# Attention with row maxima: pairing two heads' score matmuls, and maxima tiles of two heads with 512 keys

**Trace summary.** One profiled execution on the slowest core, in us unless ns is written; L12 is line 12 of the kernel. 1 busy time (PEld: TensorE's weight loads), 2 busy tenths in 40 slices (PEclk: granted clock), 3 DMA queues, 4 the chain that ended last, 5 costly groups with the idle time before them and its releaser, 6 DMA issues.

```text
span 872.0 us, 15633 instructions
## 1 busy us (share of the span) xinstructions
PE 788.1 (90%) x4955; PEld 235.8 (27%) x4957; DVE 691.3 (79%) x796; ACT 616.5 (71%) x1181; POOL 172.4 (20%) x291
## 2 busy tenths in 40 slices
PE   7488999999989899999988899999998999899976
PEld 4012222322322123322322223322232223222323
DVE  7689888898888688898878778889888988888212
ACT  3027878778777677778767777768877787778861
POOL 3000301330022402521030500613021200212021
PEclk9569999999999899999999999999999999999999
DMA  3750000082230000064212000026222000000000
GB/s 114 177 121 2 2 2 15 1 189 39 40 88 2 3 2 1 27 138 91 40 54 39 2 2 2 26 46 145 39 44 59 1 2 3 26 3 2 2 25 12
DMA packets 26131, 35.46 MB, mean 41 GB/s; under 512 B 5376, under 2 KB 14336, under 8 KB 26048
## 3 DMA queue, kind: packets, MB, share of 16 engines
q1 hardware_dynamic: 26048, 34.42, 17.5%
HBM read 18.94 MB, written 15.47 MB: 39 GB/s over the span
## 4 chain that ended last, share of the span: by engine, by line
PE 68%; DVE 13%; ACT 7%; issue 6%; DMA 3%; POOL 2%; SPq 1%; POOLq 0%; ACTq 0%; DVEq 0%
PE pv_bank L427 26%; PE score_bank L396 23%; DVE neg_max L734 9%; ACT probs L616 7%; PE row_bank L413 6%; PE row_bank L523 4%; PE score_bank L516 3%; DMA stacked_max<-max_row 1%; PE score_bank L458 1%; PE pv_bank L492 1%; PE row_bank L474 1%; DMA q_op<-stacked_max 1%; PE row_bank L450 1%; PE score_bank L446 1%; DVE stats L653 1%
## 5 line engine op out<-in xcount | busy, mean ns | idle before, releaser
L734 DVE TENSOR_REDUCE neg_max<-row_bank 128x1 f32<-128x1024 f32 x512 | 617.0, 1222 | 124.5 <-PE row_bank L413 117.7
L616 ACT ACTIVATE probs<-score_bank 128x512 f32<-128x512 f32 x1024 | 549.6, 599 | 164.3 <-PE score_bank L396 161.5
L413 PE MATMUL row_bank<-k_op,q_op 51*128 51x512 bf16 x1024 | 331.2, 395 | 31.8 <-DVE neg_max L734 19.0
L396 PE MATMUL score_bank<-q_op,k_op 54*128 54x512 bf16 x1024 | 327.9, 386 | 31.3 <-ACT probs L616 21.1
L427 PE MATMUL pv_bank<-probs,v_cur 128*32 128x512 f32 x2048 | 275.1, 609 | 0.7 <-ACT probs L616 0.7
L396 PEld LDWEIGHTS score_bank<-q_op,k_op 54*128 54x128 bf16 x1024 | 72.9, 93 | 352.7 <-ACT probs L616 313.9
L413 PEld LDWEIGHTS row_bank<-k_op,q_op 51*128 51x128 bf16 x1024 | 69.9, 94 | 85.7 <-DVE neg_max L734 69.2
L806 POOL CAST max_parts<-neg_max 128x16 bf16<-128x16 f32 x32 | 6.3, 196 | 368.1 <-DVE neg_max L734 368.1
L427 PEld LDWEIGHTS pv_bank<-probs,v_cur 128*32 128x32 f32 x2048 | 40.4, 108 | 82.7 <-issue 57.4
L596 ACT ACTIVATE max_row<-score_bank 48x128 bf16<-48x128 bf16 x32 | 8.4, 262 | 41.5 <-PE score_bank L480 41.5
L523 PE MATMUL row_bank<-wt,hid 128*128 128x128 f32 x256 | 36.2, 286 | 1.2 <-ACT hid L606 0.8
(11 more groups left out here) (96 smaller groups left out, 400.6 us busy)
## 6 DMA issues: line engine op xcount, KB each, us to landing
q_op<-stacked_q SPq DMA_DIRECT2D x32, 192.0 KB
k_op<-stacked_k SPq DMA_DIRECT2D x32, 192.0 KB
stacked_q<-q_parts SPq DMA_DIRECT2D x16, 192.0 KB, 2.9
stacked_k<-k_parts SPq DMA_DIRECT2D x16, 192.0 KB, 3.0
xT<-x_t SPq DMA_DIRECT2D x4, 512.0 KB, 4.7
stacked_q<-q_parts SPq DMA_DIRECT2D x16, 128.0 KB, 3.0
stacked_k<-k_parts SPq DMA_DIRECT2D x16, 128.0 KB, 3.1
resid_in<-x SPq DMA_DIRECT2D x8, 256.0 KB, 2.8
```

The lines of the kernel that those rows point to most:

```text
L396: nc.tensor.matmul(bank[:], k_op[rows, 2 * g + pair, c * P:(c + 1) * P], q_op[rows, 2 * g + pair, qh * HALF:(qh + 1) * HALF], start=True, ...
L413: mm = nc.tensor.matmul(half_of(bank, kh), q_op[r:r + KB, 2 * g + pair, q0:q0 + P], half_of(k_op[r:r + KB, 2 * g + pair], kh), start=True, ...
L616: nc.scalar.activation(probs[:, c % PROBS_RING, hh, :], bank[:], ACT.Exp).then_inc(S["score_read"], 1)
L734: nc.vector.tensor_reduce(neg_max[:, unit % 2, hh, t:t + 1], bank[:], AX_X, ALU.max, negate=True).then_inc(S["row_read"], 1)
```

**Timings so far.**

| what | value |
|---|---|
| median of 3 runs | 878.02 us (872.95 to 879.47) |
| the profiled execution's own time | 873.74 us |
| its span in the trace | 872.0 us |
| PE busy | 788.1 us (90%) |
| VectorE busy | 691.3 us (79%) |
| ScalarE busy | 616.5 us (71%) |
| score matmuls, L396 | x1024, mean 386 ns |
| maxima matmuls, L413 | x1024, mean 395 ns |
| values matmuls, L427 | 275.1 us busy |
| exponentials, L616 | x1024, mean 599 ns |
| shares of the chain that ended last | PE 68%, DVE 13%, ACT 7% |

**Task.**

```python
q, k, v = (split(x @ W.T + b) for W, b in ((Wq, bq), (Wk, bk), (Wv, bv)))   # (4, 16, 1024, 8)
q_stp = q @ Wqs.T + bqs
cross_kv = jnp.cross(k @ Wks.T + bks, v @ Wvs.T + bvs, axis=-1)
scores = (einsum('bhqd,bhkd->bhqk', q, k) + einsum('bhqc,bhkc->bhqk', q_stp, cross_kv)) * temp
out = einsum('bhqk,bhkd->bhqd', softmax(scores), v)
x = layernorm(x + merge(out) @ Wo.T + bo)
x = layernorm(x + relu(x @ W1 + b1) @ W2 + b2)
```

**Patch.** The head pairs of a step become (0, 1) and (2, 3) in place of (0, 2) and (1, 3). A maxima tile is now 128 queries of such a pair with 512 keys, so two tiles cover what two tiles of one head each covered; its two matmuls are of an even and an odd head. Within a step both score matmuls are issued, then the maxima matmuls; they alternated before. VectorE writes partial maxima per half of the keys, and once per unit a minimum of the negated parts joins them, for which GpSimd's split waits. In steps without maxima the values are no longer put ahead of the last head's scores.

```diff
-HEAD_PAIRS = ((0, 2), (1, 3))
+HEAD_PAIRS = ((0, 1), (2, 3))
...
-    return [(n // (2 * TILES), n % (2 * TILES) // GH, n % GH ^ 1) for n in range(first, last)]
+    return [(n // (2 * TILES), n % (2 * TILES) // GH, n % GH // 2, n % 2) for n in range(first, last)]
...
-        neg_max = sb("neg_max", [P, 2, GH, HT], F32)
+        part_max = sb("part_max", [P, 2, 2, GH, HT], F32)
+        neg_max = sb("neg_max", [P, GH, HT], F32)
...
                     for tile in tiles:
-                        unit, t, hh = tile
-                        r, pair = head_rows(hh)
+                        unit, t, kh, heads = tile
...
-                        for kh in range(2):
-                            mm = nc.tensor.matmul(half_of(bank, kh), q_op[r:r + KB, 2 * g + pair, q0:q0 + P],
+                        for n in range(2):
+                            r, pair = head_rows(HEAD_PAIRS[heads][n])
+                            mm = nc.tensor.matmul(half_of(bank, n), q_op[r:r + KB, 2 * g + pair, q0:q0 + P],
                                                   half_of(k_op[r:r + KB, 2 * g + pair], kh), start=True, stop=True)
-                            if kh:
-                                mm.then_inc(S["row_filled"], 1)
-                            yield
+                        mm.then_inc(S["row_filled"], 1)
...
-                    rows = max_pass(step.maxima)
...
                         for hh in step.heads:
-                            if hh == LAST_HEAD and not step.maxima and step.pv:
-                                values(*step.pv)
                             scores(u, c, hh)
-                            next(rows, None)
-                    for _ in rows:
-                        pass
-                    if step.pv and (step.maxima or not step.exp):
+                    max_pass(step.maxima)
+                    if step.pv:
                         values(*step.pv)
...
+                    elif kind == "max_split":
+                        buf = i % 2
+                        dve.wait_ge(S["row_read"], seg.after("row", ("max", (i, HT - 1, 1, 1))))
+                        nc.vector.tensor_tensor(neg_max[:], part_max[:, buf, 0], part_max[:, buf, 1],
+                                                ALU.min).then_inc(S["max_joined"], 1)
...
-                        nc.vector.tensor_reduce(neg_max[:, unit % 2, hh, t:t + 1], bank[:], AX_X, ALU.max,
+                        nc.vector.tensor_reduce(part_max[:, unit % 2, kh, first:first + 2, t],
+                                                bank[:].rearrange("p (n k) -> p n k", k=HALF), AX_X, ALU.max,
                                                 negate=True).then_inc(S["row_read"], 1)
...
-                        pool.wait_ge(S["row_read"], seg.after("row", tile))
+                        pool.wait_ge(S["max_joined"], seg.after("joined", ("max_split", i)))
```

More of the change, by code:

```diff
@@ L63 @@
     "stage_v": {"staged": 1},
-    "max_split": {"max_split": 1, "pool_step": 3},
+    "max_split": {"joined": 1, "max_split": 1, "pool_step": 3},
     "max_rows": {"score": 1, "max_stored": 16},
@@ L78 @@
          "staged", "max_split", "max_stored", "shift0", "shift1", "resid", "resid_bo", "ln_stats", "ln1", "x1_b2", "out",
-         "out_stored", "dve_step", "pool_step")
+         "out_stored", "joined", "dve_step", "pool_step")
 LOAD_DMAS, LOAD_KB_DMAS, SHIFT_DMAS, STORE_DMAS = 4, 2, 2, 6
@@ L351, in build @@
               "shift1_loaded", "resid_loaded", "resid_biased", "ln_stats", "rstd_ready", "ln1_done", "x1_biased", "out_ready", "out_stored",
-              "dve_step", "pool_step")}
+              "max_joined", "dve_step", "pool_step")}
         group_stored = [S[f"group{g}_stored"] for g in range(GROUPS)]
@@ L402, in max_pass @@
                     for tile in tiles:
-                        unit, t, hh = tile
-                        r, pair = head_rows(hh)
+                        unit, t, kh, heads = tile
                         qh, g = divmod(unit % UNITS, GROUPS)
-                        if t == 0 and hh == 1:
+                        if t == 0 and kh == 0 and heads == 0:
                             wait(pe, group_loaded[g], seg.after(f"loaded{g}", ("load_kb", g)) if unit >= UNITS
@@ L731, in emit @@
                     for tile in step.maxima:
-                        unit, t, hh = tile
+                        unit, t, kh, heads = tile
+                        first = HEAD_PAIRS[heads][0]
                         bank = filled(("max", tile))
-                        nc.vector.tensor_reduce(neg_max[:, unit % 2, hh, t:t + 1], bank[:], AX_X, ALU.max,
+                        nc.vector.tensor_reduce(part_max[:, unit % 2, kh, first:first + 2, t],
+                                                bank[:].rearrange("p (n k) -> p n k", k=HALF), AX_X, ALU.max,
                                                 negate=True).then_inc(S["row_read"], 1)
@@ L799, in job @@
                     elif kind == "max_split":
-                        buf = i % 2
-                        tile = ("max", (i, HT - 1, GH - 2))
-                        pool.wait_ge(S["row_read"], seg.after("row", tile))
+                        pool.wait_ge(S["max_joined"], seg.after("joined", ("max_split", i)))
                         alone(pool)
-                        nm, r = neg_max[:, buf], max_rest
+                        nm, r = neg_max[:], max_rest
                         then(nc.gpsimd.tensor_copy(max_parts[:, :, 0, :], nm))
```

**Effect.** New time over old: 1.0040, so close to no change.

The changed kernel takes 879.13 us, median of 22 runs (876.57 to 881.28), against 874.68 us before (22 runs). The ratio is 1.0040, 95% interval 1.0025 to 1.0055: slower by about 3.5 us, as the means of the runs say too (the two medians differ by 4.5). The profiled executions, one of each kernel, have spans of 878.5 and 872.0 us, so those two differ by 6.5 us. The forecast was 895 us, counted as 17 us more than the 878.02 us that three runs had shown for the kernel before.

A forecast was written before the change was run, and what follows sets the result against it. The prediction took a score-exponential-values loop to bound attention-only chunks, 2.40 us becoming 2.61, above VectorE's 2.44. Loss 17 us, plus half of 4 us for minima, less 2 us in the last batch: +17 on 878.02, 895 us, range 874 to 910.

The forecast's parts named there:

- chunks with a projection or feed-forward job: Chunks where no score is held: the same four matmul pairs in another order, so no change in cost.
- the loop that was named: Attention-only chunks: first score, exponential, held fourth score, values, next first score; 0.21 us added to 2.40, making 2.61 us.
- the term for the loss: 102 chunks with maxima and no job or only their transposition, 0.17 us each above VectorE's pace: 17 us.
- the prediction's own rival: VectorE, not the loop, paces attention-only chunks and hides the lone matmul: 876 us; chance of within 1% 0.28.
- The minima: 32 added minima, a fraction of a microsecond each: about 4 us in all, of which half shows.
- The end of the last batch: Where no maxima are left, paired scores may return 2 us.

**Why the prediction was wrong.**

The prediction added 17 us, for 102 chunks in which a lone maximum matmul would come between a held score and the values; it expected nothing from the chunks with a projection or feed-forward job. The change makes the kernel slower by only 3.5 us (ratio 1.0040, 1.0025 to 1.0055) because two effects of the new order of issue almost cancel. The order before alternates scores and maxima matmuls; the new one issues both scores of a step first, then both maxima matmuls. That adds one matmul slot (one matmul, or two side by side) in front of the values where the fourth and last score of a chunk is the held instruction, worth about +16.8 us. It removes one where the first maximum matmul of a chunk's second step is held, behind a job that fills one of the two row banks (row-bank job), worth about -13.3 us. Both figures are from runs that put the alternating order of the kernel before back into one kind of step, with all else of the change in place:

| order in ordinary steps | order behind a row-bank job | time, us |
|---|---|---|
| alternating | alternating | 875.6 |
| alternating | scores first | 862.4 |
| scores first | alternating | 892.4 |
| scores first | scores first (the change) | 879.1 |

Scores first in the ordinary steps costs 892.4 - 875.6 = 16.8 or 879.1 - 862.4 = 16.7 us; behind a row-bank job it gains 875.6 - 862.4 = 13.2 or 892.4 - 879.1 = 13.3 us. That these leave 3.5 us is arithmetic, the last row less the first; what the two rows between them show is that each effect is as large with the other as without it. The first three are medians of 10, 4 and 5 runs beside a kernel before of 875.8 us, the last is the median of 22 runs beside one of 874.7. By their ratios to the kernel before (1.0004, 0.9843, 1.0175 and 1.0040) the loss comes to 15.0 or 17.3 us and the gain to 14.1 or 11.8, so either is known to a few us.

- Right: the loop that was named. The prediction said that in a chunk without a job the fourth score is held for the first exponential, that behind it the second maximum matmul would now stand alone, and that this adds 0.21 us and makes the period 2.61 us. The trace has 2.61 us (2.67 in the batches outside the loop of the program, from 2.45), and with the alternating order back it is 2.45 again.
- Too small, by little, the term for the loss: each such chunk was priced at 0.17 us, on the ground that VectorE's two maxima of 1.222 us set a floor of 2.44 us. They didn't: before the change these chunks took 2.39 us in the loop of the program, and two reductions back to back last 2.36 us. The whole 0.21 us was added, and in 14 chunks with a short transposition too. By the two traces, one execution each, the loss is about 20 us (12.8 + 5.5 + 2.1); by the runs it is 16.8, so the total of this term came out near although its price for a chunk was low, which is luck.
- Wrong, and the step that failed: "chunks with a projection or feed-forward job, where no score is held, should cost the same". That holds for 55 of them (3.13 us before, 3.14 after, 2.5 us more in all), whose job fills a score bank. In 71 others the job takes one of the two row banks (normalisation, output projection, second feed-forward product, two row projections). There the held instruction is not a score but the maximum matmul, waiting 0.44 us for VectorE in the chunk shown. Before, a lone maximum matmul, then the fourth score beside the second maximum matmul, stood between the release and the values: 0.53 us. After, the two maxima matmuls run as one pair: 0.32 us. The chunk fell from 3.49 to 3.25 us, and the runs put the gain at 13.3 us in all, where the prediction had nothing. The two waits were there to be read. Of the page before (count | busy us, mean ns | idle before, releaser):

```profile
L413 PE MATMUL row_bank<-k_op,q_op 51*128 51x512 bf16 x1024 | 331.2, 395 | 31.8 <-DVE neg_max L734 19.0
L396 PE MATMUL score_bank<-q_op,k_op 54*128 54x512 bf16 x1024 | 327.9, 386 | 31.3 <-ACT probs L616 21.1
```

  The maxima matmuls stood idle 19.0 us for VectorE's reductions (12.4 of them in the row-bank chunks, by the trace), the scores 21.1 us for the exponentials. The prediction followed only the second.
- Luck: 879.1 us lies inside the stated 874 to 910, and near the 876 us of the prediction's own rival, by which VectorE sets the pace and hides the lone matmul. This supports neither: the chunks without a job did become longer, 2.45 to 2.67 us, so the lone matmul was not hidden; the time is low because of the gain behind the row-bank jobs, which the prediction did not have.
- A rival reading of that gain, that ScalarE gets the fourth score earlier, fell. With the old pairs and tiles, and the scores issued first behind row-bank jobs, ScalarE did run its four exponentials without a break, and the kernel took 875.8 us, ratio 0.9993 (0.9967 to 1.0019). There both maxima matmuls are of one head and lie on the same partitions; they ran one behind the other, 0.60 us for the two, and the values again started 0.53 us after the release.
- The minima: half of an estimated 4 us was expected to show. With the alternating order put back and everything else of the change kept, the ratio is 1.0004 (0.9974 to 1.0034), and the 14 chunks with a minimum and no other job lost 0.21 us each, like those without one.
- The end of the last batch: 2 us were expected back where no maxima are left. The four chunks with a feed-forward product went from 2.94 to 2.73 us, but those without a job from 2.39 to 2.45; together with the two chunks at its edges they returned about 0.4 us.

The Trainium skill, page "TensorEngine Tiling (Array Packing)", section "Tiling Modes", says that different tiles of the array "can execute LdWeights and Matmul in parallel". The traces agree: with the alternating order put back, a score and a maximum matmul on the two row groups (partitions from 0 and from 64), 0.39 us each, both start at 416.13, and the values follow at 416.45.

**What to carry to other kernels.**

Where the matmuls run in the order of their issue, as in these timelines, look in each stage for the instruction that is held, and count the slots between it and the next long piece of work. In this kernel pairing what stood behind the hold was worth a slot, 0.21 to 0.24 us a chunk, and finishing a score earlier ahead of it was worth nothing (875.8 us, as before). A kernel with several rings can have a different held instruction in different stages, so one issue order can gain in one and lose in another; chosen by stage it gave 862.4 us here, where either order alone gave 875.6 or 879.1. And when a change moves the time little, sort the intervals by stage before believing that nothing happened.

**What the runs showed of the hardware.**

VectorE's reductions overlapped a little when they came back to back: a single one is 1.23 us in the timeline, two without a gap last 2.36 us and not 2.46, so count times mean was not a floor here.

A pair of matmuls on the two row groups took 0.32 us in the chain where the kind of work changed, and 0.21 us behind another such pair, about 0.1 us less. The Trainium skill, page "TensorEngine Tiling (Array Packing)", section "Tiling Modes", says that changing the tiling mode drains TensorE. The 0.1 us fits that, but no run here separates it from other costs of the change of work.
